# Gates of the two-layer expert stages carried to all partitions by DMA through DRAM instead of by TensorE

## What was changed

In f0, f1 and f3 the gate rows stay in fp32. They are stored from SBUF to a DRAM tensor chunk by chunk, and read back with each row repeated over 64 partitions, in seven groups of experts a stage, into a tile that holds all 24 gates of the stage. The matrix products that spread the gates, and ScalarE's copies of them, are gone, and so is f3's splitting of the weights into three bf16 parts. First layers run 22, 14 and 16 units ahead in f0, f1 and f3, where it was 16, 8 and 10. The gate logits of a stage are computed in the tail of the stage before, chunk by chunk as the normalised input comes, and the numbers of filler products change. In the tails of four stages (linear attention, scan, f2, mamba) ScalarE squares all three chunks before it takes the first logarithm.

```diff
+def tail_logits(chip, k, name, group, e2):
+    nc, pe = chip.nc, chip.nc.tensor
+    chip.need(pe, group)
+    for j in range(NT):
+        if j % 3 == 0:
+            pe.wait_ge(chip.ln_out, NCH * k + j // 3 + 1)
+        last = nc.tensor.matmul(chip.pc[0:TT, 1, e2 * j:e2 * j + e2], chip.xl[:, TT * j:TT * j + TT],
+                                chip.w(name + "_gate"), start=True, stop=True)
+    last.then_inc(chip.logits, 1)
...
@@ linear_attention, mamba (tail_scalar -> norm_scalar also in scan_attention and experts3)
-            keep_clock(chip, pc[:, 1], 3)
+            keep_clock(chip, pc[:, 0], 2)
+            tail_logits(chip, k_next, "f0", 1, 16)
...
-            tail_scalar(chip, k_next)
+            norm_scalar(chip, k_next)
...
@@ route_vector
+    if kind == "logits":
+        nc.vector.tensor_tensor(tg[:, :, 0:e2], by_tile(o1), by_tile(o2), ALU.add).then_inc(s["gates"], 1)
+        return 1
...
-EARLY = {"switch": 16, "mask": 8, "logits": 10}
+EARLY = {"switch": 22, "mask": 14, "logits": 16}
...
-GATE_RING = 3
+FIRST_COUNTED = 12
+GATE_GROUPS = [(0, 0, 2), (0, 2, 4), (0, 4, 8), (1, 0, 4), (1, 4, 8), (2, 0, 4), (2, 4, 8)]
@@ experts2
-        gs, ge = sb(name + "gs", [P, GATE_RING, CH]), sb(name + "ge", [P, 2, CH])
+        gs, ge = sb(name + "gs", [P, NCH, n_e, CH]), sb(name + "ge", [P, 2, CH])
...
         @block.sync
         def _(sp):
+            kept = chip.gate_rows[name]
+            for c in range(NCH):
+                sp.wait_ge(s["rows_sb"], 1 if switch else c + 1)
+                sp.dma_start(kept[:, c * CH:(c + 1) * CH], r["rows"][0:e2, c * CH:(c + 1) * CH]).then_inc(s_kept[c], 16)
+            for n, (c, first_e, end_e) in enumerate(GATE_GROUPS):
+                sp.wait_ge(s_kept[c], 16)
+                for b in range(NB):
+                    sp.dma_start(gs[64 * b:64 * b + 64, c, first_e:end_e, :],
+                                 kept[n_e * b + first_e:n_e * b + end_e, c * CH:(c + 1) * CH].unsqueeze(0)
+                                 .to_broadcast([64, end_e - first_e, CH])).then_inc(s_gate[n], 16)
...
-            for j in range(NT):
-                last = nc.tensor.matmul(pc[0:TT, 1, e2 * j:e2 * j + e2], chip.xl[:, TT * j:TT * j + TT],
-                                        chip.w(name + "_gate"), start=True, stop=True)
-            last.then_inc(s["logits"], 1)
...
-            def spread(q):
-                c, e = divmod(q, n_e)
-                if q >= 2:
-                    pe.wait_ge(s["spread_sb"], q - 1)
-                nc.tensor.matmul(gate_bank[q % 2][:, 0:CH], sel(e), chunk(r["rows16"], c),
-                                 start=True, stop=True).then_inc(s["spread"], 1)
...
-            def gate_sb(q):
-                act.wait_ge(s["spread"], q + 1)
-                if q >= GATE_RING:
-                    act.wait_ge(s["scaled"], q - GATE_RING + 1)
-                nc.scalar.activation(gs[:, q % GATE_RING], gate_bank[q % 2][:, 0:CH], ACT.Copy).then_inc(s["spread_sb"], 1)
...
             def gated(q):
                 c, e = divmod(q, n_e)
                 v.wait_ge(s["second"], hc * (q + 1))
-                v.wait_ge(s["spread_sb"], q + 1)
+                for n, (at_c, first_e, _) in enumerate(GATE_GROUPS):
+                    if (c, e) == (at_c, first_e):
+                        v.wait_ge(s_gate[n], 16 * NB)
...
-                nc.vector.scalar_tensor_tensor(ge[:, q % 2], pa[:, q % 2, 0:CH], col(e, hc), gs[:, q % GATE_RING],
+                nc.vector.scalar_tensor_tensor(ge[:, q % 2], pa[:, q % 2, 0:CH], col(e, hc), gs[:, c, e],
                                                ALU.add, ALU.mult).then_inc(s["scaled"], 1)
```

More of the change, by code:

```diff
@@ L107, in __init__ @@
         self.ln_log, self.ln_rstd, self.ln_out = self.sem("ln_log"), self.sem("ln_rstd"), self.sem("ln_out")
+        self.logits = self.sem("next_logits")
+        self.gate_rows = {n: nc.dram_tensor(n + "_gate_rows", (16, TP), F32, kind="Internal").ap() for n in ("f0", "f1", "f3")}
         self.norms = 0
@@ L225, in norm_rstd, with norm_scalar, tail_scalar @@
     nc.scalar.activation(chunk(chip.rs, c), chunk(chip.sq, c), ACT.Exp, scale=-0.5).then_inc(chip.ln_rstd, 1)
-def norm_scalar(chip, k):
+def norm_scalar(chip, k, centred_in=CENTRED_IN, variance_in=VARIANCE_IN):
     for c in range(NCH):
-        norm_square(chip, k, c, CENTRED_IN[c])
+        norm_square(chip, k, c, centred_in[c])
     for c in range(NCH):
-        norm_rstd(chip, k, c, VARIANCE_IN[c])
-def tail_scalar(chip, k, centred_in=CENTRED_IN, variance_in=VARIANCE_IN, twice=False):
+        norm_rstd(chip, k, c, variance_in[c])
+def tail_scalar(chip, k, centred_in, variance_in, twice=False):
+    nc, a = chip.nc, chip.nc.scalar
     for c in range(2):
@@ L527, in first_best @@
         steps.settle(v, nc.vector.tensor_tensor(one_hot[:, :, :], cand[:, :, :], over_experts(mm), ALU.is_equal))
-    v.wait_ge(s["logits"], 1)
+    v.wait_ge(*s["logits"])
     steps.settle(v, nc.vector.tensor_tensor(
@@ L613, in route_tiles @@
     r["rows"] = sb(name + "rows", [n_rows, TP])
-    r["rows16"] = sb(name + "rows16", [128, TP], BF16)
+    if name == "f2":
+        r["rows16"] = sb(name + "rows16", [128, TP], BF16)
     r["name"] = name
     return r
-EARLY = {"switch": 16, "mask": 8, "logits": 10}
+EARLY = {"switch": 22, "mask": 14, "logits": 16}
 GATES_AFTER = {"switch": 8, "mask": 6, "logits": 10}
 ROUTED_AFTER = {"switch": 4, "mask": 8, "logits": 6}
-GATE_RING = 3
+FIRST_COUNTED = 12
+GATE_GROUPS = [(0, 0, 2), (0, 2, 4), (0, 4, 8), (1, 0, 4), (1, 4, 8), (2, 0, 4), (2, 4, 8)]
 def experts2(chip, name, ws, slab_loaded, group, n_e, hc, func, kind, out=None):
@@ L640, in experts2 @@
     switch = kind == "switch"
-    k_rows = 3 * e2 if kind == "logits" else e2
-    n_rows = 34 if switch else k_rows
+    n_rows = 34 if switch else e2
     wide = SLAB2[hc]
@@ L647, in experts2 @@
         hs = sb(name + "hs", [128, ring, NB, CH])
-        gs, ge = sb(name + "gs", [P, GATE_RING, CH]), sb(name + "ge", [P, 2, CH])
+        gs, ge = sb(name + "gs", [P, NCH, n_e, CH]), sb(name + "ge", [P, 2, CH])
         r = route_tiles(chip, sb, name, n_e, n_rows)
+        s_kept = [chip.stage_sem(f"{name}_rows_kept{c}") for c in range(NCH)]
+        s_gate = [chip.stage_sem(f"{name}_gates_loaded{n}") for n in range(len(GATE_GROUPS))]
         s = {x: chip.stage_sem(name + "_" + x) for x in
-             ("logits", "d", "exp", "gap", "weights", "gates", "rows", "rows_f", "rows_sb", "total", "first", "act", "second", "zero", "spread", "spread_sb",
+             ("d", "exp", "gap", "weights", "gates", "rows", "rows_f", "rows_sb", "total", "first", "act", "second", "zero",
               "scaled", "added", "const", "const_sb", "written", "done", "step")}
@@ L654, in experts2 @@
             cnt, zero, thr = sb("cnt", [e2, TP]), sb("zero", [e2, TP]), sb("thr", [e2, 1])
-            picked, yp, yn, bias = (sb("switch" + x, [P, TP]) for x in ("picked", "positive", "clipped", "bias"))
+            picked, bias = (sb("switch" + x, [P, TP]) for x in ("picked", "bias"))
+            yp, yn = (sb("switch" + x, [P, CH]) for x in ("positive", "clipped"))
             probs = sb("probs", [P, TP])
-            mk = sb("mk", [P, TP], mybir.dt.uint32)
+            mk = sb("mk", [P, CH], mybir.dt.uint32)
         block = ctx.enter_context(nc.Block())
@@ L660, in experts2 @@
         n_gates = 3 if switch else 1
+        s["logits"] = (chip.logits, {"f0": 1, "f1": 2, "f3": 3}[name])
         h_done = (s["done"], 1) if switch else (s["added"], n_e)
@@ L665, in experts2 @@
         hidden = [chip.psum[:, 3:5], chip.psum[:, 5:7]]
-        gate_bank = [chip.psum[:, 7], chip.psum[:, 2]]
         const_bank = [chip.psum[:, n] for n in (0, 1, 2, 0, 1, 2)]
@@ L675, in col @@
             return slabs[:, e, hid + 64 * hc + n:hid + 64 * hc + n + 1]
-        def sel(e):
-            at = e * 2 * wide + 2 * (hid + 65 * hc + 1)
-            return ws[:, :].bitcast(BF16)[:, at:at + 128]
         def unit(n):
@@ L736, in constant @@
                     pe.wait_ge(s["const_sb"], n - NCH + 1)
-                    rows, weights = chunk(r["rows"][0:k_rows], c), chip.w(name + "_b2", rows=k_rows)
+                    rows, weights = chunk(r["rows"][0:e2], c), chip.w(name + "_b2", rows=e2)
                 else:
@@ L751, in _ @@
             if switch:
-                for n in range(routed, early - 4):
+                for n in range(routed, FIRST_COUNTED):
                     first(n)
@@ L759, in _ @@
                                  start=True, stop=True).then_inc(s["total"], 1)
-                for n in range(early - 4, early):
+                for n in range(FIRST_COUNTED, early):
                     first(n)
-                pe.wait_ge(s["rows_sb"], NCH)
+                pe.wait_ge(s["rows_sb"], 1)
                 for n in range(NCH, 2 * NCH):
@@ L772, in _ @@
                         first(m + early)
[L773 to L778, removed]
+                if n == 0 and not switch:
```

(49 more changed lines are left out.)

## The computation

```
# f0: switch, 8 experts, hidden 256, capacity C
idx, prb = argmax(softmax(x @ gate_w + gate_b)), its probability
y = relu(x @ w1[idx] + b1) @ w2[idx] + b2        # kept only for the first C tokens of an expert
h = h + nan_to_num(y * prb * kept)
# f1: 8 experts, hidden 128: the best two, unweighted
mask = one_hot(top_k(x @ Wg + bg, 2)).sum(-2)
h = h + einsum('ted,te->td', gelu(x @ W1 + b1) @ W2 + b2, mask)
# f3: 8 experts, hidden 128: the best two, weighted by a softmax of their logits
combine = (one_hot(top_k(x @ Wg + bg + bias, 2)) * softmax(vals)).sum(1)
h = h + einsum('ted,te->td', relu(x @ W1 + b1) @ W2 + b2, combine)
```

## The kernel as it stood

| | before |
|---|---|
| time, median of 3 runs | 587.08 us (582.5 to 588.33) |
| profiled execution: its time | 582.0 us |
| its span | 580.2 us |
| granted TensorE clock, mean | 0.962 |
| busy: TensorE / its weight loads | 487.6 us (84%) / 229.2 us (40%) |
| busy: VectorE / ScalarE / GpSimd | 317.7 us (55%) / 304.5 us (52%) / 134.3 us (23%) |
| DMA moved | 14.55 MB |

### Profiler output for the unedited kernel

One profiled execution on the slowest core, in us unless ns is written; L12 is line 12 of the kernel. 1 busy time (PEld: TensorE's weight loads), 2 busy tenths in 40 slices (PEclk: granted clock), 3 DMA queues, 4 the chain that ended last, 5 costly groups with the idle time before them and its releaser, 6 DMA issues. The chain is left out here.

```text
span 580.2 us, 6505 instructions
## 1 busy us (share of the span) xinstructions
PE 487.6 (84%) x2084; PEld 229.2 (40%) x2092; DVE 317.7 (55%) x455; ACT 304.5 (52%) x465; POOL 134.3 (23%) x103
## 2 busy tenths in 40 slices
PE   3989899998899899896799889477776777898896
PEld 2346443443365443343443445122222222454341
DVE  0063241324425433485146479899996999554434
ACT  1083575664342677442471596366562565274672
POOL 0000100000000035500200003466662666200157
PEclk9999888999999999997999997799997999998999
DMA  8910000000000000020000200000000000000000
GB/s 290 423 64 1 1 2 0 1 1 0 2 1 1 1 1 0 7 90 0 2 1 1 72 1 0 0 0 0 0 1 1 0 0 0 1 0 1 1 13 25
DMA packets 2979, 14.55 MB, mean 25 GB/s; under 512 B 576, under 2 KB 1216, under 8 KB 2056
## 3 DMA queue, kind: packets, MB, share of 16 engines
q1 hardware_dynamic: 2556, 14.13, 6.3%
q10 hardware_dynamic: 396, 0.07, 0.1%
HBM read 13.68 MB, written 0.52 MB: 24 GB/s over the span
## 5 line engine op out<-in xcount | busy, mean ns | idle before, releaser
L1714 POOL TENSOR_TENSOR a3pr<-a3hst,a3cs 128x1024 f32<-128x1024 f32 x32 | 75.4, 2355 | 51.1 <-DVE a3hst L1792 35.9
L1544 PE MATMUL psum<-a3pr,small 128*128 128x512 f32 x128 | 63.3, 617 | 24.2 <-POOL a3pr L1714 24.2
L1792 DVE TENSOR_TENSOR_SCAN a3hst<-a3da,a3h,psum 128x1024 f32<-128x1024 f32 x32 | 75.1, 2347 | 4.2 <-DVE psum L1788 0.2
L1666 ACT ACTIVATE a3cs<-psum 128x1024 f32<-128x1024 f32 x32 | 32.8, 1024 | 45.6 <-POOL a3pr L1714 34.2
L197 PE MATMUL psum<-small 128*128 128x342 f32 x146 | 51.1, 497 | 0.3 <-PEq L644 0.3
L803 ACT ACTIVATE f0hs<-psum,f0slab 128x684 f32<-128x684 f32 x48 | 37.9, 829 | 25.4 <-PE psum L711 25.2
L1544 PEld LDWEIGHTS psum<-a3pr,small 128*128 128x128 f32 x128 | 21.8, 189 | 55.4 <-POOL a3pr L1714 39.8
L1788 DVE TENSOR_TENSOR psum<-a3u,psum 128x1024 f32<-128x1024 f32 x32 | 38.7, 1209 | 4.5 <-remote 4.2
L711 PE MATMUL psum<-xl,f0slab 64*128 64x342 f32 x192 | 38.5, 524 | 1.4 <-ACT f0hs L803 0.8
L1662 ACT ACTIVATE a3da<-a3dt,a3an 128x1024 f32<-128x1024 f32 x32 | 36.8, 1150 | 5.4 <-DVE a3hst L1792 4.0
L890 DVE COPY_PREDICATED switchpicked<-f0gs,psum 128x342 f32<-128x342 uint32 x24 | 13.0, 541 | 46.3 <-PE psum L727 46.1
(11 more groups left out here) (353 smaller groups left out, 832.9 us busy)
## 6 DMA issues: line engine op xcount, KB each, us to landing
xt<-x_dram SPq DMA_DIRECT2D x2, 1152.0 KB, 8.3
f0slab<-f_slab_dram SPq DMA_DIRECT2D x1, 1804.0 KB, 18.6
xt<-x_dram SPq DMA_DIRECT2D x2, 896.0 KB, 13.0
f2slab<-f_slab_dram SPq DMA_DIRECT2D x1, 1350.0 KB, 5.8
f1slab<-f_slab_dram SPq DMA_DIRECT2D x1, 1032.0 KB, 23.8
f3slab<-f_slab_dram SPq DMA_DIRECT2D x1, 1032.0 KB, 25.7
a3sel<-selbc_dram SPq DMA_DIRECT2D x1, 1024.0 KB, 4.8
small<-small_dram SPq DMA_DIRECT2D x1, 786.5 KB, 20.1
```

The source lines that it names most:

```text
L1544: last = nc.tensor.matmul(y_bank[:, half], chip.w("ident"), pr[:, k, 512 * half:512 * half + 512], start=False, stop=False, skip_group_che ...
L1666: nc.scalar.activation(cs[:, k], c_at, ACT.Copy).then_inc(s["c_sb"], 1)
L1714: nc.gpsimd.tensor_tensor(pr[:, k], hst[:, k], cs[:, k], ALU.mult).then_inc(s["prod"], 1)
L1792: nc.vector.tensor_tensor_scan(hst[:, k], da[:, k], b_at[k], h0[:, b, bass.ds(2 * i + k, 1)], ALU.mult, ALU.add).then_inc(s["scan"], 1)
```

## A guess before measuring

TensorE was taken to bound the expert stages, unevenly. Gains of 4 us (logits in tails), 4 (f0), 1.5 (f1), 1.5 (f3) and 4 (normalisation order) sum to 15 us, 14 expected: 573 us, range 562 to 584.

## On the chip

Run time went down by 2.8%.

The changed kernel takes 569.92 us (median of 4 runs, 568.65 to 571.54); the kernel before took 587.47 us beside it (median of 4). The ratio is 0.972 with a 95% interval of 0.966 to 0.978. The kernel before scatters more than its first three times told: in 19 runs taken later, on one chip, its median was 583.88 us (581.19 to 588.35). Against that the gain is 14.0 us. The two profiled executions, spans 580.2 and 566.9 us, differ by 13.3 us, and that is what the traces can explain.

A forecast was written before the change was run, and what follows sets the result against it.

The forecast's parts named there:

- Spreads off TensorE: In f0, f1 and f3, 72 gate spreads, 19.1 us busy, leave TensorE; they stand for about 15 us of its time.
- Six more first layers ahead: In f0, f1, f3: ScalarE's pace loses 1.3 us each; longer closing runs at GpSimd's pace lose about 2 us in f1, f3.
- The transfer hides: In f0, f1, f3: the gates' 4.2 MB a stage, 11 us by bytes, is covered by the six extra first layers.
- way to a slower kernel: Gate rows cost 0.23 us each, 44 us a stage; f1 and f3 some 13 us late, 599 us; slower by over 1%: 0.10.
- Logits in the tail: The 54 gate logits, 5.8 us, move into tails, two thirds replacing filler: about 1.3 us less in three stages, 4 us.
- Squares first: In four tails, the new order of normalisations removes part of waits such as 1.88 us: about 1 us each.

## Review

### Why the prediction was right, and where its terms were off

The forecast was 573 us, 14 us less than before: 7 us in the three expert stages and 8 us in the tails, of which it kept 14. Measured were 569.92 us, 14.0 us below the kernel before by its larger sample and 17.5 us by the smaller one, and 13.3 us between the two traces: 7.7 us less in the expert stages and 8.6 us less in five tails, against 2.6 us more in scan and mamba and 0.5 us more ahead of them. The main cause of the gain is twofold, and both halves were shown by themselves. With the gates' transfer alone (leads and unsplit weights with it, old tails) the kernel took 577.05 us, with the new tails alone 578.28 us, where the kernel before took 583.88 us: 6.8 and 5.6 us. The two halves of the forecast have the right size, but both in part by luck, as their terms show.

- **Spreads off TensorE are worth what TensorE bounds.** The forecast counted 15 us of TensorE's time for the 72 matrix products that spread the gates and kept 7 us of it, since a longer lead and GpSimd's additions would take the rest. The three expert stages gave 5.1, 1.4 and 1.3 us (4, 1.5 and 1.5 were forecast). In f0 the pitch of two units went from 2.91 to 2.65 us. In f1 and f3 the last 16 and 18 additions on GpSimd take 0.98 us each in a row and set the end, whatever TensorE saves. How much of f3's 1.3 us comes from the weights that are no longer split, for which TensorE had waited 1.59 us, no run shows.
- **Six more first layers ahead cost 1.3 us in each stage, and 2 us more in f1 and f3.** Mis-sized. Added to the kernel before by themselves, they made it 4.9 us slower (588.8 us), with 2.2 us of it in f1 and 1.35 us in f3, where the forecast had 3.3 each, and nothing in f0, where it had 1.3. Taken out of the changed kernel, they leave its time at 568.79 us: f1 gets 1.2 us shorter, f3 0.4 us longer, since TensorE then waits 2.29 us for the first gates of f3. So they do little beyond covering the way through DRAM.
- **Luck in the sum of these two.** With the leads of before in the changed kernel, the expert stages are 6.1, 2.5 and 0.8 us shorter than before, waits for the gates included: 9.5 us, of which the longer leads take 1.8 us. The forecast had 15 less 8. Both terms were too large, and their errors nearly cancel.
- **The transfer hides.** Right: in the changed kernel no engine's wait ended with a load of gates. The forecast had 11 us a stage by bytes against 44 us by packets; it took 19 us by the packets' measured 0.091 us, within the 30 us that f1 and f3 have for it. The forecast's way to a slower kernel (599 us) needed 0.23 us a packet, which was the mean of packets of 5.5 KB and no price of a row of 1.4 KB.
- **Logits in the tail, 1.3 us in each of three stages.** Right in kind, 0.9 us in size where it can be read: 0.95 us in row attention's tail, where the order of the norm did not change, and 0.92 us between the last `xl` and f0's first layer behind linear attention.
- **Squares first, 1 us in each of four tails.** ScalarE squares all three chunks before it takes the first logarithm. f2's tail, which has no logits, gave 1.4 us; linear attention's and mamba's gave 2.3 us each, logits included. TensorE's waits for a square fell from 10.4 to 2.9 us in all. Without the logits that leaves about 1.4 us in each of the three: more than forecast. In scan's tail a gain cannot be seen, as the clock moves the stage by more.
- **Missed: f0's tail, 1.6 us in the trace.** The forecast had no term for the filler products moved there, and without these 1.6 us the tails would have given 7.0 us, not 8.6: luck again. Before, the filler stood behind the last mean, ran at half the clock (3.54 us for 1.89) and ended the stage 1.7 us after the data were ready; at 1.89 us it would have ended with them. Ahead of the wait it costs nothing. The three traces with the filler behind the mean have this tail at 13.91, 13.87 and 15.21 us. Ahead of the wait it took 12.30 us in the changed kernel and 12.23 with the new tails alone, but 13.89 us in the changed kernel with the shorter leads of before. So how much of it is the place and how much the clock stays open.
- **Dropped: the idea, taken from the first two traces, that fewer filler products ahead of scan make it 2 us longer.** With the gates' transfer kept and the old tails and filler products put back, scan took 42.35 us, and 42.45 to 42.68 us in every other trace but the one of the kernel before (40.71 us). After the same idle time of TensorE, 2.66 us, the clock fell to half for longer or shorter. Why the one trace differs wasn't found.

### What to carry to other kernels

Work taken off the busiest engine is worth its time only in the stretches that this engine ends: go through a stage by its phases (ahead of the gates, alternating, closing run) and ask for each which engine sets the pace. A trip through DRAM can replace products that merely copy a row to many partitions, if enough independent work lies ahead of the first use; that work is the price of the trip and has to be counted against the gain. Here the price was within the noise: 569.92 us with the longer leads, 568.79 us with the old ones. Put filler where the engine waits anyway, not behind the last product that the next stage needs: there a fall of the clock makes the next stage wait for it, as it did in f0's tail.

### What the runs showed of the hardware that was not expected

The same stage can differ by 1.5 to 2 us from trace to trace by the clock alone: scan took 40.71 or some 42.5 us, and f2's experts 34.59 us in four traces and 36.2 us in two, whose clock was 0.67 and 0.66 in one stretch of 5 us, where the trace before had 1.00. Runs of one kernel scatter with the clock too: the fastest of the 19 of the kernel before, 581.19 us, had a mean clock of 0.961, the slowest, 588.35 us, 0.949. The Trainium skill, "TensorE: Matmul & The Clock Gate", Part 1, says that the number of matmuls at half clock at the start of a kernel varies from run to run of the same kernel. The stages here lie in the middle of a kernel and the traces are of different kernels, so they are in keeping with it but do not test it. So a difference of 1 us in a single stage of one trace is not evidence here, and the table above is to be read with that in mind. What repeats over the traces is: row attention's tail took 10.69, 10.77 and 10.69 us with the old tails, and 9.74, 9.74 and 9.75 us with the new ones.

Loads that repeat a row of 1.4 KB over 64 partitions ran at some 220 GB/s, with the 16 engines recorded as busy throughout (a share of 1.11 and 1.08), as in this stretch of f1 after the change (granted clock, DMA share and GB/s at the end):

```profile
203.00:206.00 3.00, 3.00 (x20) 1.35 (x20) 1.49 (x4) 1.55 (x2) 1.70 (x2) 1.00 1.11 228
206.00:209.00 3.00, 3.00 (x20) 1.43 (x22) 1.50 (x3) 1.55 (x2) 2.03 (x3) 1.00 1.08 217
```

TensorE is busy throughout and its clock full. Over the whole of f1, GpSimd's additions take 0.85 us each as before, and VectorE's gate products 574 ns where it was 571: the 4.2 MB did not slow the engines to be seen.
